# The expert stage rewritten: normalisation scaled on ScalarE, results evicted in runs of four

## The chip, the core and the metric

The kernel runs on one core of one Trainium2 chip. The metric is device time in microseconds (us) from start to end of one launch; lower is better.

The engines are named as the profile names them: PE is TensorE (PEld its weight load), DVE is VectorE, ACT is ScalarE, POOL is GpSimd, SP is the engine whose queue issues all DMAs of this kernel. PSUM is used as eight banks of 512 float32 columns.

## What is computed

Sixteen sequences of 512 tokens with 256 channels (`x`). First four layers of an RWKV block (time mixing with a scan, channel mixing with a 1024-wide squared ReLU), which the change leaves alone. Then a mixture of experts on top of it:

```python
x = x + layers(layernorm(x))
y = layernorm(x)
# 32 experts x 4 sets; groups of g = 32 tokens; d = 256, f = 32
logits = einsum('bntd,des->bntes', y, Wc) + bc + tie
perm = (logits == max(logits, over t))              # one token of a group per expert and set
permuted = einsum('bntd,bntes->bnesd', y, perm)
inner = relu(einsum('bnesd,esdf->bnesf', permuted, W1) + b1)
result = einsum('bnesf,esdf->bnesd', inner, W2) + b2
x = x + einsum('bnesd,bntes->bntd', result, perm)
```

All arrays are float32.

## The kernel before

The program has two parts, one after the other. `layers` writes its result to `x_mem` in DRAM. `experts`, which alone is changed, works on two chunks of eight sequences (`CHUNKS` = 2, `CH` = 8). Every engine has a program of its own, written out by hand; the order on each engine is the order of the code, and engines wait for each other by semaphores. On PE, ACT and DVE one hardware loop (`Fori`) runs over the two chunks; SP's program is written out for both.

A chunk goes through four stages, which the texts name as follows.

- **Gather**, for each sequence `s`. DVE's `norm(s)` adds the two loaded inputs (`x_mem` into `xa`, `x_in` into `xi`) and takes mean and variance (four BATCH_NORM_STATS2, four aggregates); POOL raises the variance to the power of minus a half; DVE then writes the normalised rows over `xi` with four TENSOR_SCALARs (subtract mean, multiply). PE transposes them (`transpose_norm`), ACT copies them out (`channels`), PE makes `logits`, DVE's `choose` makes the 0/1 matrix `perm`, PE and ACT transpose it to `pT` (`transpose_perm`, `perm_rows`), and PE's `gather(s, 0)` and `gather(s, 1)` multiply rows by `pT`, each into banks 4 to 7. Of each four banks ACT copies three and DVE one into `perm_x`. A gather waits for both copies of the gather before it. The normalisation runs two sequences ahead.
- **Up**: W1 on `perm_x`, DVE's ReLU into `inner`. `inner` and `xi` are the same memory.
- **Down**: W2 on `inner`. One group `q` is two experts, four sets and both channel halves, 16 groups in a chunk. Its 16 results of 128 columns lie in four banks, and 16 instructions (eight on ACT, eight on DVE) move them to `res_t`, each adding its bias, with 1 KB from element to element in SBUF. Group `q` waits until group `q - 2` is moved.
- **Back**, for 32 tiles `t` of 128 tokens: PE transposes `res_t`, ACT and DVE copy (`res`), PE multiplies by `perm` (the combine), DVE's `add(t)` adds it onto the stored rows of `x1_mem`, which SP has loaded again into `xa` (`fetch_x1`), four sequences at a time, and SP stores `out`.

SP's `weights` loads W1 and W2 in parts of 1 MB into the two halves of `ring`. In chunk 0, SP loads the next chunk's rows (`fetch`) one by one as `out` of a sequence is stored.

## Time and profile before

| | |
|---|---|
| time before, median of 3 runs | 3389.13 us (3386.26 to 3391.37) |
| the profiled execution's own time | 3387.58 us |
| its span, first to last instruction | 3385.4 us |
| PE busy | 3142.1 us (93%) |
| DVE busy | 2903.9 us (86%) |
| ACT busy | 1645.5 us (49%) |
| POOL busy | 175.4 us (5%) |
| data moved by DMA | 141.36 MB |
| mean granted TensorE clock | 0.964 |

The span begins with `layers`; the expert stage starts at about 2958 us, when SP issues its first load, and takes the last 427 us. A busy share is an average over the whole span, so the stage has to be read by itself, in windows. The granted clock is given as a share of 2.4 GHz. In the rows a timeline line is: start in us, length in us, engine, source line, operation, output and input with their shapes, count, and in brackets the idle time before and what ended it.

### The profile page before, as it was taken

Reading aid. Unit: us, or ns where it says so; the run is one execution under the profiler, and the core shown is the slowest. Engines: PE = TensorE matmul, PEld = TensorE weight load, DVE = VectorE, ACT = ScalarE, POOL = GpSimd, SP = SyncE. Lnnn points to the kernel's source line nnn. Section 1 sums busy time; section 2 is a strip of 40 time slices with the busy share of each in tenths; the row PEclk is TensorE's granted clock in tenths of the full one; section 3 lists DMA queues with packets and bytes.
Section 4 is the critical chain, followed back from the end, with each engine's and each line's share of the span. In section 5 each row is a group of like instructions: output and inputs, shape, how many; then the busy total and the mean of one; then the engine's idle time right before and its main releaser. Section 6 shows DMA issues by size and latency. Waiting matters only on the chain. (4 is left out here: it accounts for less than half of the span.)

```text
span 3385.4 us, 45883 instructions
## 1 busy us (share of the span) xinstructions
PE 3142.1 (93%) x16128; PEld 2387.8 (71%) x16128; DVE 2903.9 (86%) x5347; ACT 1645.5 (49%) x2006; POOL 175.4 (5%) x119
## 2 busy tenths in 40 slices
PE   2899999999999999999999999999999999867768
PEld 1676777677777777777777777777777777646456
DVE  7999999998888888888888889889888888366667
ACT  1444544454555555555555555555555555335245
POOL 1101001100000000000000000000000000000000
PEclk8999999999999999999999999999999999977898
DMA  2000000001100000011000000010000000053443
GB/s 76 11 15 25 25 19 19 25 25 53 33 23 19 25 25 25 25 50 40 25 25 25 25 25 25 28 46 34 19 25 25 25 25 13 24 173 135 142 138 113
DMA packets 116107, 141.36 MB, mean 42 GB/s; under 512 B 4400, under 2 KB 111280, under 8 KB 112944
## 3 DMA queue, kind: packets, MB, share of 16 engines
q1 hardware_dynamic: 116016, 140.14, 12.6%
q8 instruction: 57, 0.93, 0.1%
q14 instruction: 34, 0.28, 0.0%
HBM read 89.80 MB, written 50.33 MB: 41 GB/s over the span
## 5 line engine op out<-in xcount | busy, mean ns | idle before, releaser
L283 PE MATMUL pair<-wcv_w,kf 128*128 128x256 f32 x4096 | 905.1, 379 | 3.7 <-ACT kf L382 3.7
L283 PEld LDWEIGHTS pair<-wcv_w,kf 128*128 128x128 f32 x4096 | 773.2, 190 | 133.4 <-issue 34.1
L275 PE MATMUL pair<-xk_hi,wck_w_hi 128*128 128x512 f32 x1024 | 411.5, 402 | 5.3 <-DVE xk_lo L598 5.3
L275 PE MATMUL pair<-xk_hi,wck_w_lo 128*128 128x512 f32 x1024 | 399.5, 390 | 0.0
L275 PE MATMUL pair<-xk_lo,wck_w_hi 128*128 128x512 f32 x1024 | 399.4, 390 | 0.0
L283 PE MATMUL pair<-wo_w,rw 128*128 128x256 f32 x1024 | 261.5, 414 | 63.6 <-DVE rw L641 63.6
L371 ACT ACTIVATE h<-pair,par 128x512 f32<-128x512 f32 x256 | 185.2, 774 | 264.9 <-PE pair L293 259.4
L415 ACT ACTIVATE th<-pair 128x1024 f32<-128x1024 f32 x64 | 65.5, 1024 | 501.0 <-PE pair L266 501.0
L398 ACT ACTIVATE v_sb<-pair 128x1024 f32<-128x1024 f32 x64 | 65.5, 1023 | 474.2 <-PE pair L266 474.2
L283 PEld LDWEIGHTS pair<-wo_w,rw 128*128 128x128 f32 x1024 | 213.2, 210 | 105.5 <-issue 70.0
L382 ACT ACTIVATE kf<-kf 128x1024 f32<-128x1024 f32 x256 | 271.1, 1059 | 8.1
L380 ACT ACTIVATE kf<-pair 128x1024 f32<-128x1024 f32 x256 | 257.7, 1006 | 3.8 <-PE pair L275 3.8
L524 DVE TENSOR_TENSOR xd<-h 128x1024 f32<-128x1024 f32 x128 | 156.4, 1222 | 96.9 <-ACT h L371 96.9
L266 PE MATMUL pair<-k_x,kvr_w 128*128 128x512 f32 x512 | 232.0, 596 | 4.4 <-DVE k_x L529 4.4
L283 PE MATMUL pair<-wcr_w,xd 128*128 128x256 f32 x1024 | 231.7, 379 | 2.3 <-issue 2.3
L266 PE MATMUL pair<-r_x,kvr_w 128*128 128x512 f32 x512 | 230.4, 592 | 0.3 <-DVE y L568 0.2
L266 PE MATMUL pair<-v_x,kvr_w 128*128 128x512 f32 x512 | 230.2, 592 | 0.0
L275 PEld LDWEIGHTS pair<-xk_hi,wck_w_hi 128*128 128x128 f32 x1024 | 192.9, 188 | 45.2 <-issue 5.7
L448 POOL TENSOR_TENSOR rstd<-ve,eps_pow 128x8 f32<-128x8 f32 x65 | 106.3, 1636 | 2272.2 <-DVE ve L476 2272.2
L275 PEld LDWEIGHTS pair<-xk_hi,wck_w_lo 128*128 128x128 f32 x1024 | 192.6, 188 | 40.6
L275 PEld LDWEIGHTS pair<-xk_lo,wck_w_hi 128*128 128x128 f32 x1024 | 192.8, 188 | 39.6
L283 PEld LDWEIGHTS pair<-wcr_w,xd 128*128 128x128 f32 x1024 | 189.7, 190 | 26.1 <-issue 2.9
(104 smaller groups left out, 4921.4 us busy)
## 6 DMA issues: line engine op xcount, KB each, us to landing
x_mem<-x SPq DMA_DIRECT2D x64, 512.0 KB, 2.9
x<-x_mem SPq DMA_DIRECT2D x48, 512.0 KB, 3.9
xa<-x_mem SPq DMA_DIRECT2D x32, 512.0 KB, 3.9
ring<-w_in SPq DMA_DIRECT2D x16, 1024.0 KB, 4.8
x<-x_in SPq DMA_DIRECT2D x16, 512.0 KB, 3.9
inner<-x_in SPq DMA_DIRECT2D x16, 512.0 KB, 5.4
x_mem<-xa SPq DMA_DIRECT2D x16, 512.0 KB, 6.3
out<-xa SPq DMA_DIRECT2D x16, 512.0 KB, 3.0
```

Source lines behind the costliest of these rows:

```text
L266: last = pe.matmul(pair[:, m, :], w[:, cb, m * P:(m + 1) * P], inp[:, cb, :], start=cb == 0, stop=cb == CB - 1)
L275: last = pe.matmul(pair[:, j, :], w[a][:, cb, m * P:(m + 1) * P], inp[b][:, cb, :], start=cb == 0 and a + b == 0, stop=cb == CB - 1 and (a ...
L283: last = pe.matmul(pair[:, t // 2, (t % 2) * C:(t % 2 + 1) * C], inp[:, b, t * P:(t + 1) * P], w[:, b, :], start=b == 0, stop=b == nb - 1)
L371: last = act.activation(h[a][:, cb, 1:], pair[:, cb, :], ACT.Identity, bias=col(bi, n, cb), scale=col(wi, n, cb))
L380: act.activation(wide, flat(pairs[(j + 3) % 4]), ACT.Relu).then_inc(relu_done, 1)
L382: act.activation(wide, wide, ACT.Square).then_inc(squared, 1)
L398: act.activation(v_sb[:], pairs[1][:], ACT.Identity).then_inc(v_copied, 1)
L415: act.activation(th[:], pairs[0][:], ACT.Tanh, scale=0.5).then_inc(th_ready, 1)
L448: pool.tensor_tensor(rstd[:], ve[:], eps_pow[:], ALU.pow).then_inc(rs, 1)
L524: dve.tensor_tensor(xd[a][:], h[a][:, :, 1:], h[a][:, :, 0:T], ALU.subtract).then_inc(ds_[a], 1)
```

## The change

- The four TENSOR_SCALARs that write the normalised rows leave DVE. DVE computes `shift` = -mean x rstd (`norm_shift`), and ACT writes rows x rstd + shift with four ACTIVATEs, which take scale and bias from SBUF (`scale`), two sequences ahead and ahead of `perm_rows`.
- All four banks of a gather are copied by ACT; DVE copies none.
- Down: a group `q` is now four experts (`RUN`) and one channel half. The bias is a matmul of its own (`b2` against columns of the identity, 512 result columns per set), onto which the four experts accumulate with a column step of four. One instruction of 512 elements moves a bank, in runs of four neighbouring elements; two on ACT and two on DVE per group. Still 16 groups. The (expert, set) pairs are ordered set-major, in the inputs too.
- The stored rows come back into `ring` (`xo`), so they are loaded only when the down stage is over; `xa` and `xi` are then free, and SP queues the next chunk's four fetches at once.
- Within the back stage of chunk 0 DVE takes the statistics of the next chunk's first two sequences (at `t` = 16 and 28) and ACT scales them (at 19 and 31).
- ACT's and DVE's chunk loops are written out; PE keeps its loop. POOL's power also waits until ACT has used the `rstd` before.

```diff
-        b2 = sb("b2", [P, CB, ES])
+        b2 = sb("b2", [P, C])
         st, mv = sb("st_e", [P, TT, 6]), sb("mv_e", [P, TT, 2])
-        ve, rstd = sb("ve_e", [P, TT]), sb("rstd_e", [P, TT])
+        ve, rstd, shift = sb("ve_e", [P, TT]), sb("rstd_e", [P, TT]), sb("shift_e", [P, TT])
...
+        xo = ring[:].rearrange("p b (r t c) -> p (b r) t c", t=TT, c=C)
...
-        C1 = E_ // 2
+        RUN = 4
+        C1 = CB * E_ // RUN
+
+        def results(q, s):
+            es = E_ * s + RUN * (q // CB)
+            return res_t[:, :, q % CB, es:es + RUN]
         TD = CH * TT
...
-                sp.dma_start(xa[:, s % ROWS], dram_rows(x1_mem, n)).then_inc(xr_loaded, 16)
+                sp.dma_start(xo[:, s % ROWS], dram_rows(x1_mem, n)).then_inc(xr_loaded, 16)
...
-                    weights(w1_in, c, 0, 0)
-                    weights(w1_in, c, 1, 1)
+                weights(w1_in, c, 0, 0)
+                weights(w1_in, c, 1, 1)
...
                 sp.wait_ge(x1_stored, 16 * (CH * c + CH))
+                sp.wait_ge(w2d, C1 * (c + 1))
                 for s in range(ROWS):
                     fetch_x1(c, s)
                 if c + 1 < CHUNKS:
-                    sp.wait_ge(w2d, C1 * (c + 1))
-                    weights(w1_in, c + 1, 0, 0)
-                    weights(w1_in, c + 1, 1, 1)
+                    for s in range(ROWS):
+                        fetch(c + 1, s)
                 for s in range(CH):
                     n = CH * c + s
                     sp.wait_ge(fin, TT * n + TT)
                     if n:
                         sp.wait_ge(stored, 16 * n)
-                    sp.dma_start(dram_rows(out, n), xa[:, s % ROWS]).then_inc(stored, 16)
+                    sp.dma_start(dram_rows(out, n), xo[:, s % ROWS]).then_inc(stored, 16)
                     if s + ROWS < CH:
                         sp.wait_ge(stored, 16 * n + 16)
                         fetch_x1(c, s + ROWS)
-                    elif c + 1 < CHUNKS:
-                        sp.wait_ge(stored, 16 * n + 16)
-                        fetch(c + 1, s + ROWS - CH)
...
-            with pool.Fori(0, SEQS) as n:
+            pool.wait_ge(var, 1)
+            pool.tensor_tensor(rstd[:], ve[:], eps_pow[:, 0:TT], ALU.pow).then_inc(rs, 1)
+            with pool.Fori(1, SEQS) as n:
                 pool.wait_ge(var, n + 1)
+                pool.wait_ge(xn, n)
                 pool.tensor_tensor(rstd[:], ve[:], eps_pow[:, 0:TT], ALU.pow).then_inc(rs, 1)
 
...
-                    pe.wait_ge(gat_dve, 2 * CH * c + k)
...
-                                                 perm_x[:, cb, e * S_ + s, :], start=cb == 0, stop=cb == CB - 1,
+                                                 perm_x[:, cb, E_ * s + e, :], start=cb == 0, stop=cb == CB - 1,
...
-                        pe.wait_ge(inn, E_ * c + E_ - 8 * (1 - q))
+                        pe.wait_ge(inn, E_ * c + (E_ if q else 4))
                     else:
                         pe.wait_ge(res_act, C1 * c + q - 1)
                         pe.wait_ge(res_dve, C1 * c + q - 1)
-                    for j in range(2):
-                        e = 2 * q + j
-                        pe.wait_ge(inn, E_ * c + e + 1)
-                        for cb in range(CB):
-                            for s in range(S_):
-                                last = pe.matmul(banks[4 * (q % 2) + s][:, (CB * j + cb) * NG:(CB * j + cb + 1) * NG],
-                                                 w2[EF * s:EF * s + EF, (e // OCT) % 2, e % OCT, cb * P:(cb + 1) * P],
-                                                 inner[EF * s:EF * s + EF, e, :], start=True, stop=True,
-                                                 tile_position=(EF * s, 0))
+                    cb = q % CB
+                    e = RUN * (q // CB)
+                    for s in range(S_):
+                        pick = ident[EF * s:EF * s + EF, EF * s + e:EF * s + e + RUN]
+                        pe.matmul(banks[4 * cb + s][:].rearrange("p (n j) -> p n j", j=RUN),
+                                  b2[EF * s:EF * s + EF, cb * P:(cb + 1) * P],
+                                  pick.unsqueeze(1).to_broadcast([EF, NG, RUN]), start=True, stop=False, tile_position=(EF * s, 0))
+                    for j in range(RUN):
+                        for s in range(S_):
+                            last = pe.matmul(banks[4 * cb + s][:, j::RUN],
+                                             w2[EF * s:EF * s + EF, (e // OCT) % 2, (e + j) % OCT, cb * P:(cb + 1) * P],
+                                             inner[EF * s:EF * s + EF, e + j, :], start=False, stop=j == RUN - 1,
+                                             tile_position=(EF * s, 0))
                     last.then_inc(w2d, 1)
 
...
-            with act.Fori(0, CHUNKS) as c:
+            def scale(n):
+                slot_n = n % CH % ROWS
+                act.wait_ge(shifts, n + 1)
+                for t in range(TT):
+                    last = act.activation(xi[:, slot_n, t, :], xa[:, slot_n, t, :], ACT.Identity,
+                                          bias=shift[:, t:t + 1], scale=rstd[:, t:t + 1])
+                last.then_inc(xn, 1)
+
+            scale(0)
+            scale(1)
+            for c in range(CHUNKS):
                 act.wait_ge(chunk_free, c + 1)
 
...
-                        for g in range(GT - 1):
+                        for g in range(GT):
                             n0 = TD * g + TT * s
                             last = act.activation(perm_x[:, r, :, n0:n0 + TT],
                                                   banks[4 + g][:].rearrange("p (es t) -> p es t", t=TT), ACT.Identity)
                         last.then_inc(gat_act, 1)
+                    if s + 2 < CH:
+                        scale(CH * c + s + 2)
                     if s + 1 < CH:
                         perm_rows(s + 1)
...
-                        for j in range(2):
-                            es = (2 * q + j) * S_ + s
-                            for cb in range(CB):
-                                last = act.activation(res_t[:, :, cb, es], banks[4 * (q % 2) + s][:, (CB * j + cb) * NG:(CB * j + cb + 1) * NG],
-                                                      ACT.Identity, bias=b2[:, cb, es:es + 1])
+                        last = act.activation(results(q, s), banks[4 * (q % CB) + s][:].rearrange("p (n j) -> p n j", j=RUN), ACT.Identity)
...
+                    if c + 1 < CHUNKS and t in (TD // 2 + 3, TD - 1):
+                        scale(CH * (c + 1) + t // (TD - 1))
...
+            def norm_stats(n):
+                slot_n = n % CH % ROWS
+                dve.wait_ge(xo_loaded, 32 * n + 32)
+                xs, xw = xa[:, slot_n], xi[:, slot_n]
+                dve.tensor_tensor(xs, xs, xw, ALU.add).then_inc(x1_done, 1)
+                dve.wait_ge(x1_done, n + 1)
+                for t in range(TT):
+                    last = dve.bn_stats(st[:, t, :], xs[:, t, :])
+                last.then_inc(stats, 1)
+                dve.wait_ge(stats, n + 1)
+                for t in range(TT):
+                    last = dve.bn_aggr(mv[:, t, :], st[:, t, :])
+                last.then_inc(aggr, 1)
+                dve.wait_ge(aggr, n + 1)
+                dve.tensor_scalar(ve[:], mv[:, :, 1], EPS, None, ALU.add).then_inc(var, 1)
+
+            def norm_shift(n):
+                dve.wait_ge(rs, n + 1)
+                if n:
+                    dve.wait_ge(xn, n)
+                dve.scalar_tensor_tensor(shift[:], mv[:, :, 0], -1.0, rstd[:], ALU.mult, ALU.mult).then_inc(shifts, 1)
...
-            with dve.Fori(0, CHUNKS) as c:
-                def norm(s):
-                    n = CH * c + s
...
-                    held(dve, spare[:], x1_done, n + 1)
...
-                    for t in range(TT):
-                        last = dve.tensor_scalar(xw[:, t, :], xs[:, t, :], mv[:, t, 0:1], rstd[:, t:t + 1],
-                                                 ALU.subtract, ALU.mult)
-                    last.then_inc(xn, 1)
...
-                norm(0)
-                choose(0)
-                norm(1)
+            for n in range(2):
+                norm_stats(n)
+                norm_shift(n)
+            for c in range(CHUNKS):
+                choose(CH * c)
                 for s in range(CH):
                     if s + 2 < CH:
-                        norm(s + 2)
-                    for r in range(2):
-                        dve.wait_ge(gat, 2 * (CH * c + s) + r + 1)
-                        for g in range(GT - 1, GT):
-                            n0 = TD * g + TT * s
-                            last = dve.tensor_copy(perm_x[:, r, :, n0:n0 + TT],
-                                                   banks[4 + g][:].rearrange("p (es t) -> p es t", t=TT))
-                        last.then_inc(gat_dve, 1)
-                        if r == 0 and s + 1 < CH:
-                            choose(s + 1)
+                        norm_stats(CH * c + s + 2)
+                    if s + 1 < CH:
+                        choose(CH * c + s + 1)
+                    if s + 2 < CH:
+                        norm_shift(CH * c + s + 2)
 
...
-                        for j in range(2):
-                            es = (2 * q + j) * S_ + s
-                            for cb in range(CB):
-                                last = dve.tensor_scalar(res_t[:, :, cb, es], banks[4 * (q % 2) + s][:, (CB * j + cb) * NG:(CB * j + cb + 1) * NG],
-                                                         b2[:, cb, es:es + 1], None, ALU.add)
+                        last = dve.tensor_copy(results(q, s), banks[4 * (q % CB) + s][:].rearrange("p (n j) -> p n j", j=RUN))
                     last.then_inc(res_dve, 1)
...
-                    xs = xa[:, (t // TT) % ROWS, t % TT, :]
+                    xs = xo[:, (t // TT) % ROWS, t % TT, :]
...
+                    if c + 1 < CHUNKS and t in (TD // 2, TD - 4):
+                        norm_stats(CH * (c + 1) + t // (TD - 4))
+                    if c + 1 < CHUNKS and t in (TD // 2 + 2, TD - 2):
+                        norm_shift(CH * (c + 1) + t // (TD - 2))
...
-        "b2_in": a["L0_ffn_b2"].reshape(ES, CB, P).transpose(2, 1, 0),
+        "b2_in": a["L0_ffn_b2"].transpose(1, 0, 2).reshape(ES, C),
```

`choose` is as before, with the sequence's number as its argument, and `C1` is 16 in both kernels.

On ACT, in the gather stage, from one sequence's `perm_rows` to the next one's. Before (L955 is `perm_rows`, L948 `channels`, L966 the gather's copies; L944 and L963 are the sequencer's own):

```order
L955 ACTIVATE work<-bank 128x512
L944 REGISTER_ALU
L948 ACTIVATE work<-bank 128x512 x2
L963 REGISTER_ALU
L966 ACTIVATE big<-bank 128x128x4 x3
L963 REGISTER_ALU
L966 ACTIVATE big<-bank 128x128x4 x3
L954 ISA
L955 ACTIVATE work<-bank 128x512
```

The same place in the changed kernel (L975 is `perm_rows`, L968 `channels`, L986 the copies, L953 `scale`):

```order
L975 ACTIVATE work<-bank 128x512
L968 ACTIVATE work<-bank 128x512 x2
L986 ACTIVATE big<-bank 128x128x4 x8
L953 ACTIVATE inner<-xa,shift_e,rstd_e 128x256 x4
L975 ACTIVATE work<-bank 128x512
```

Two copies and four scales are new between one `perm_rows` and the next.

On SP, from the end of the up and down stages' weight loads to the second store of `out` in chunk 0. Before (L759 weights, L753 `fetch_x1`, L797 store of `out`):

```order
L759 DMA ring<-w_in 128x2048 x6
L753 DMA xa<-x_mem 128x4x256 x4
L759 DMA ring<-w_in 128x2048 x2
L797 DMA out<-xa 128x4x256
L753 DMA xa<-x_mem 128x4x256
L797 DMA out<-xa 128x4x256
```

The same place in the changed kernel (L766 weights, L760 `fetch_x1`, L753 and L754 `fetch`, L804 store of `out`):

```order
L766 DMA ring<-w_in 128x2048 x6
L760 DMA ring<-x_mem 128x4x256 x4
L753 DMA xa<-x_mem 128x4x256
L754 DMA inner<-x_in 128x4x256
L753 DMA xa<-x_mem 128x4x256
L754 DMA inner<-x_in 128x4x256
L753 DMA xa<-x_mem 128x4x256
L754 DMA inner<-x_in 128x4x256
L753 DMA xa<-x_mem 128x4x256
L754 DMA inner<-x_in 128x4x256
L804 DMA out<-ring 128x4x256
L760 DMA ring<-x_mem 128x4x256
```

Eight loads for the next chunk now stand ahead of the first store and of the fifth `fetch_x1`, which waits for that store.

## Rows read from the trace of the kernel before

**Rows 1.** The page's first line.

```profile
span 3385.4 us, 45883 instructions
```

**Rows 2.** Windows by stage: length, busy (count) of PE, PEld, DVE, ACT, POOL, clock, DMA.

```profile
2987.87:3056.66 68.79, 48.41 (x618) 34.31 (x617) 49.28 (x129) 36.95 (x69) 6.04 (x6) 0.87 0.41 130
3076.50:3116.31 39.81, 27.48 (x512) 23.78 (x513) 37.96 (x129) 38.12 (x128) 0.00 (x0) 0.67 0.45 151
3116.31:3169.67 53.36, 53.09 (x512) 34.06 (x512) 32.91 (x63) 19.13 (x32) 0.00 (x0) 0.96 0.54 176
3169.67:3198.83 29.16, 8.30 (x24) 4.72 (x24) 13.53 (x42) 1.68 (x3) 2.01 (x2) 0.60 0.34 110
3198.83:3268.51 69.68, 49.62 (x617) 35.37 (x617) 49.27 (x129) 36.85 (x69) 6.04 (x6) 0.87 0.36 114
3288.15:3327.85 39.70, 27.45 (x512) 23.75 (x513) 37.84 (x129) 37.99 (x128) 0.00 (x0) 0.67 0.40 134
```

**Rows 3.** Timeline, DVE, one sequence of the gather stage.

```profile
2995.28 1.22 DVE L998 TENSOR_TENSOR xa<-xa,inner 128x1024 f32<-128x1024 f32 x1
...
2999.68 1.38 DVE L1011 TENSOR_SCALAR inner<-xa,mv_e,rstd_e 128x256 f32<-128x256 f32 x4 [1.12 <-POOL rstd_e L810]
...
3004.28 1.22 DVE L998 TENSOR_TENSOR xa<-xa,inner 128x1024 f32<-128x1024 f32 x1
```

**Rows 4.** Timeline, PE, the same stage.

```profile
3004.31 1.04 PE L823 MATMUL bank<-ident,inner 128*128 128x128 f32 x8
...
3005.43 1.17 PE L854 MATMUL bank<-work,inner 32*128 32x128 f32 x32
```

**Rows 5.** Timeline, ACT, a gather's copies, and two ACTIVATEs with scale and bias from SBUF.

```profile
3006.66 1.58 ACT L966 ACTIVATE big<-bank 128x512 f32<-128x512 f32 x3 [0.19 <-PE bank L854]
...
2828.40 1.45 ACT L371 ACTIVATE h<-pair,par 128x512 f32<-128x512 f32 x2 [3.31 <-PE pair L293]
```

**Rows 6.** Timeline, the down stage of chunk 0: three groups on PE, all moves on ACT.

```profile
3082.74 1.17 PE L904 MATMUL bank<-inner,ring 32*128 32x128 f32 x32 [1.05 <-ACT big L978]
...
3089.60 2.09 PE L904 MATMUL bank<-inner,ring 32*128 32x128 f32 x32 [0.19 <-ACT big L978]
...
3111.87 1.17 PE L904 MATMUL bank<-inner,ring 32*128 32x128 f32 x32 [0.78 <-ACT big L978]
...
3077.74 38.46 ACT L978 ACTIVATE big<-bank,b 128x128 f32<-128x128 f32 x128 [21.21 <-PE bank L904]
```

**Rows 7.** Timeline, DVE, the back stage: copy of tile 2, `add(1)`, copy of tile 3.

```profile
3122.03 0.69 DVE L1069 COPY work<-bank 128x512 f32<-128x512 f32 x1 [0.50 <-PE bank L919]
...
3122.64 0.41 DVE L1063 TENSOR_TENSOR xa<-xa,bank 128x256 f32<-128x256 f32 x1
...
3123.62 0.69 DVE L1069 COPY work<-bank 128x512 f32<-128x512 f32 x1 [0.57 <-PE bank L919]
```

**Rows 8.** Timeline, SP, two fetches that follow each other at once.

```profile
2965.48 0.37 SPq L746 DMA_DIRECT2D xa<-x_mem  x1
...
2970.98 0.37 SPq L746 DMA_DIRECT2D xa<-x_mem  x1
```

**Rows 9.** DMA issues of the page: count, KB each, us to landing.

```profile
xa<-x_mem SPq DMA_DIRECT2D x32, 512.0 KB, 3.9
...
ring<-w_in SPq DMA_DIRECT2D x16, 1024.0 KB, 4.8
...
out<-xa SPq DMA_DIRECT2D x16, 512.0 KB, 3.0
```

**Rows 10.** PE's loop instruction by source line (ns: least, median, most).

```profile
L858 PEldq COMPARE_BRANCH  x2: 83/1736/3389, 3169.1 to 3380.7; - x2
```

**Rows 11.** Timeline, the turn from chunk 0 to chunk 1, DVE and PE.

```profile
3176.17 1.23 DVE L998 TENSOR_TENSOR xa<-xa,inner 128x1024 f32<-128x1024 f32 x1 [5.90 <-issue]
...
3182.02 1.97 PE L823 MATMUL bank<-ident,inner 128*128 128x128 f32 x8 [12.35 <-DVE inner L1011]
...
3191.24 0.66 PE L841 MATMUL bank<-ident,perm 128*128 128x128 f32 x4 [2.29 <-DVE perm L1025]
```

More of the change, by code:

```diff
@@ L716, in experts @@
         loaded, chunk_free = sem("loaded"), sem("chunk_free")
+        shifts = sem("shifts_e")
         xo_loaded, x1_done, x1_stored = sem("xo_loaded"), sem("x1_done"), sem("x1_stored")
@@ L721, in experts @@
         gat = sem("gat")
-        gat_act, gat_dve = sem("gat_act"), sem("gat_dve")
+        gat_act = sem("gat_act")
         w_loaded, w1d, inn = sem("w_loaded"), sem("w1d"), sem("inn")
@@ L800, in _ @@
                         fetch_x1(c, s + ROWS)
-                    elif c + 1 < CHUNKS:
-                        sp.wait_ge(stored, 16 * n + 16)
-                        fetch(c + 1, s + ROWS - CH)
+                sp.wait_ge(stored, 16 * (CH * c + CH))
             sp.wait_ge(stored, 16 * SEQS)
@@ L874, in _ @@
                 pe.wait_ge(gat_act, 2 * CH * (c + 1))
-                pe.wait_ge(gat_dve, 2 * CH * (c + 1))
                 for q in range(B1):
@@ new lines, in norm_shift, with choose @@
+            def norm_shift(n):
[3 more added lines that the diff above has]
+                dve.scalar_tensor_tensor(shift[:], mv[:, :, 0], -1.0, rstd[:], ALU.mult, ALU.mult).then_inc(shifts, 1)
+            def choose(n):
+                dve.wait_ge(lgd, n + 1)
+                l3 = perm[:, n % CH, :].rearrange("p (n t) -> p n t", t=G)
+                dve.scalar_tensor_tensor(l3, banks[2][:].rearrange("p (n t) -> p n t", t=G), bct[:, 0:1],
+                                         bct[:, 1:].unsqueeze(1).to_broadcast([P, T // G, G]), ALU.add, ALU.add)\
+                   .then_inc(lgs, 1)
+                dve.wait_ge(lgs, n + 1)
+                dve.tensor_reduce(gmax[:], l3, AX.X, ALU.max).then_inc(gm, 1)
+                dve.wait_ge(gm, n + 1)
+                dve.tensor_tensor(l3, l3, gmax[:].unsqueeze(2).to_broadcast([P, T // G, G]), ALU.is_equal).then_inc(perm_ok, 1)
@@ L1106 @@
         "ident_in": np.eye(P, dtype=f),
-        "wc_in": a["L0_ffn_Wc"].reshape(CB, P, ES).transpose(1, 0, 2),
-        "bctie_in": np.concatenate([a["L0_ffn_bc"].reshape(ES, 1),
+        "wc_in": a["L0_ffn_Wc"].transpose(0, 2, 1).reshape(CB, P, ES).transpose(1, 0, 2),
+        "bctie_in": np.concatenate([a["L0_ffn_bc"].T.reshape(ES, 1),
                                     np.broadcast_to(np.linspace(0.0, 1e-6, G, dtype=f), (ES, G))], axis=1),
```

24 lines of the change are left out of this document (removed).

## The prediction

> **What bounds the kernel now.** The span is 3385.4 us [rows 1] and the profiled execution took 3387.6 us, 1.5 us under the median of the runs. The `layers` part is untouched, so only the last 427 us can move. I read windows by stage first, then, within a stage, the timeline of each engine, to see which one never waits. The windows [rows 2] show four stages with four different limits. Gather, 68.8 and 69.7 us: PE 48, DVE 49, ACT 37 us busy, none full. Down, 39.8 and 39.7 us: DVE and ACT 38 us busy each, PE granted 0.67 of its clock. Back, 53.4 us in chunk 0: PE 53.1 us, full, DVE and ACT far below. And the turn from the last combine of chunk 0 to the first gather of chunk 1, 29.2 us, in which nobody has more than 14 us of work: a chain of handovers.
>
> In the gather stage DVE sets the pace: one sequence is 9.00 us from one addition to the next, with one wait of 1.12 us for POOL and the four normalising instructions of 1.38 us inside [rows 3]. In the down stage the 128 small moves of ACT take 38.46 us without a break, 0.30 us each [rows 6], 2.4 us for a group in which PE works 1.17 us at full clock.
>
> **Gather: slower, +18.5 for both chunks.** DVE loses the POOL wait, the 1.38 us and two bank copies of about 0.6 us, and would need some 6 us. But the work goes to ACT, and into one closed chain. Follow a sequence from the end of its `scale`: PE transposes it, 1.04 us, and gathers the sequence before it, 1.17 us [rows 4]; ACT copies four banks; PE's second gather must wait for these copies, 1.17; ACT copies four again; then ACT scales the sequence after next, and PE waits for that. Three copies take 1.58 us [rows 5], one each further 0.49 (0.60 for a copy alone), so four take 2.06. `scale` is four ACTIVATEs of 256 elements with scale and bias from SBUF. The trace has none. The pair of 512 elements with both operands takes 1.45 us, so a further one at most 0.73 [rows 5], and moves of 128 elements with a bias alone go at 0.30 [rows 6]: four of ours cost between 1.2 and 2.9. 256 elements lie a third of the way, and the pair has the right operands; I take 0.47 each, 1.9.
>
> The Trainium skill (ScalarE: Activation LUTs, What ACT_TABLE_LOAD costs) gives an ACTIVATE 186 ns plus 0.833 ns an element plus 93 ns for each operand from SBUF, with 93 ns overlap. By it four would cost 2.06 us, and the stage 1 us more per chunk than by my 1.9.
>
> The sum: 1.04 + 2 x 1.17 + 2 x 2.06 + 1.9 + four handovers of 0.06 = 9.65 us, against DVE's 9.0. `choose` has its `logits` after the first gather and is done about 1 us before ACT wants the shift, so it doesn't bind. A chunk has six such sequences, then one without `scale` (7.75) and the last (6.7): 72.3 us. That is at full clock; the stage's granted clock is 0.87 [rows 2], which is half clock for a quarter of the time. Now the 3.4 us of PE lie in the chain and nothing hides them: a quarter of 8 x 3.4 is 7 us, of which I take 6.2, since the end of the stage had little of it. 78.5 us against 68.8 and 69.7: +9.7 and +8.8. The start of chunk 0 changes by less than 1 us: choosing starts later, but the second transposition need not wait for DVE.
>
> **Down: -31 for both chunks.** 16 moves of 128 elements become four of 512, in runs of four. A DVE copy of 512 is 0.69 and the next instruction starts after 0.61 [rows 7], so two are 1.30; ACT's two are 1.1 [rows 5]. PE's group has 16 matmuls of 128 columns and four of 512, in columns the same as the 32 of before, so 1.17 [rows 6]. With two sets of banks a group costs (1.17 + 1.30 + two handovers of 0.1) / 2 = 1.34 us. 16 of them and the last moves are 22.8 us. The start is as before, since the W2 load lands only then. A W2 part takes 4.8 us to land [rows 9] and four groups last 5.4, so the loads stay hidden, barely: at a pace under 1.2 us they would bind. The clock: before, PE was starved at half of its time and fell to 1.2 GHz, where a group takes 2.09 [rows 6]; now it is busy over 80% of the time, nearer to the back stage (0.96 granted) than to this one. I add 1.5 us for a short fall: 24.3, against 39.8 and 39.7, -15.5 each.
>
> Two bounds. If the 1 KB step costs by the element, a move is 4 x 0.30 = 1.2 us [rows 6], a group 2.4, and the gain is nil; if it costs nothing, a move is that of a plain copy. The gather's copies, 128 runs of four with a step of 512 bytes, take 0.60 alone like plain ones [rows 5]; that is the nearest row, and I take it. If the bias matmuls of 512 columns didn't run side by side as the small tiles do, a group would be 2.6 us and the stage 42.
>
> A rule speaks against the new form: the Trainium skill (Advanced Engine Details and Errata, Memory Cachelines) says that PSUM has lines of 8 bytes and that non-contiguous access to it slows matmuls down, and W2's results now go out with a step of four columns. The gather's matmuls of this kernel write with just this step, `[:, t::TT]`, and 32 of them take 1.17 us [rows 4], exactly what 32 contiguous ones of the same size take [rows 6]. The trace doesn't agree with the rule; by it the down stage would gain less, by the trace nothing is lost.
>
> **Back of chunk 0: +10.6.** Here SP's queue is the cost. Let T0 be the end of the last group (3113.0 before [rows 6]). Before, the first store of `out` left SP as soon as the first sequence was added. Now SP first issues four `fetch_x1` one behind another, 4 us each [rows 9], then four fetches for the next chunk, each pair 5.4 us behind the one before [rows 8]: the last is issued at T0 + 29.3. The store of `out` leaves at 30.2, shares the DMA engines with that fetch, and lands at 34 to 36 (3.0 alone), and the fifth `fetch_x1` 4 us later, at about T0 + 39. `add(16)` needs it. `add(1)` was at 3122.64 and a tile takes 1.59 us [rows 7], so `add(16)` was due at T0 + 33.5, now at T0 + 31.6, because the last moves end 1.9 us sooner. DVE has half a microsecond of slack per tile, so PE stands about 7 us. The first statistics (3.3 us, at tile 16) fall into this wait. The second, at tile 28, don't: 3.3 - 0.6 = 2.7 us. `scale` at tile 19 takes 1.9 us where ACT is idle 1.0: +0.9. In chunk 1 there are no fetches, and the back stage keeps its length.
>
> **The turn: -14.2.** Statistics and scaling of sequence 8 are done in advance, so its transposes wait only for PE itself. PE's loop branch takes 3.39 us [rows 10], which was hidden; it now ends 2.9 us after the last combine and is exposed. From the first transposes to the end of L841 is 9.88 us [rows 11], the chain is the same, then the transposes of sequence 9, 1.97: first gather 14.9 us after the combine, against 29.16. DVE's 5.90 us without any wait before its first instruction [rows 11] go as well, as its loop is written out. The Trainium skill (Runtime: NRT & Kernel Launch, Instruction fetch mechanics) says that a taken branch out of the fetched window costs a fetch; both rows agree with it.
>
> **Sum.** 18.5 - 31 + 10.6 - 14.2 = -16.1 us on 3387.6, so 3371.5; with the 1.5 us to the median, 3373.
>
> **Rivals.**
> 1. My forecast, about -8 to -27 us: 0.55.
> 2. The gather chain doesn't bind (hand-overs overlap more, `scale` near 1.2 us, clock high) and the stall of PE in the back stage is short. For it: DVE drops to 6 us. Against: each link waits for the one before by code. Without the 18.5 it is -35, 3354: 0.17.
> 3. Gains and losses cancel within 7 us, by a down stage of some 29 us with all costs as above: 0.13.
> 4. Slower: the down stage stays at 1.2 GHz. A group is then 2.09 + handover, 2.2 us, the stage 36.6, the gain 3 each, and the sum is 18.5 - 6 + 10.6 - 14.2 = +9, 3398. It decides from a pace of 1.8 us a group on. For it: this very stage fell to 1.2 GHz after about 10 us. Against: PE's busy share goes from a half to over 80%. With the write step or the serial bias matmuls the result would be like it: 0.15.
>
> **Range.** Below, rival 2 reaches to 3350, above, rival 4 to 3398; the forecast alone is 3362 to 3381. A measurement of this kernel tells from no change about 0.2%, 6.8 us. Faster 0.72, same 0.13, slower 0.15.
>
> **What would show it.** Right: the moves of `big` in the down stage near 0.6 us, 24 us for the stage, ACT the last awaited in the gather stage at 9.6 us a sequence, DVE's addition at tile 16 waiting for a DMA for some 7 us, PE's first transposes of chunk 1 some 3 us after the last combine. Wrong: a move over 1 us, a granted clock near 0.5 in the down stage, or a gather stage as long as before.

## The result and the profile after

The changed kernel takes 3395.0 us (median of 15 runs, 3390.2 to 3396.7), the one before 3386.2 us on the same chip (15 runs). The medians are 8.8 us apart. The ratio is 1.0022, with an interval of 1.0014 to 1.0030: slower by 0.2%, where 3373 us was forecast. The profiled execution took 3392.9 us, 5.4 more than that of before; it lay 2.1 us under its median and the one of before 1.4 us over, so the lengths below add up to less than the medians show.

The windows by stage, in the order of [rows 2] (gather, down, back of chunk 0, turn, gather and down of chunk 1):

```profile
2985.83:3070.58 84.75, 56.63 (x617) 39.21 (x617) 31.14 (x81) 55.67 (x109) 6.04 (x6) 0.78 0.33 104
3091.05:3121.03 29.98, 28.49 (x640) 21.93 (x641) 20.79 (x33) 17.38 (x32) 0.00 (x0) 1.00 0.32 109
3121.03:3184.75 63.72, 52.54 (x512) 33.36 (x512) 38.82 (x85) 22.03 (x38) 2.01 (x2) 0.95 0.60 190
3184.75:3199.36 14.61, 7.58 (x25) 4.50 (x24) 4.72 (x9) 2.81 (x6) 0.00 (x0) 0.72 0.53 168
3199.36:3284.58 85.22, 57.08 (x617) 39.79 (x617) 31.78 (x84) 55.68 (x109) 6.04 (x6) 0.78 0.32 102
3305.90:3335.92 30.02, 28.49 (x640) 21.93 (x641) 20.80 (x33) 17.37 (x32) 0.00 (x0) 1.00 0.31 109
```

Against [rows 2] the gather stages grew by 16.0 and 15.5 us, although DVE lost 18 us of work in each; the down stages lost 9.8 and 9.7; the back stage of chunk 0 grew by 10.4; the turn lost 14.6. That is +7.8. All the rest gives -2.3 (the part before the first gather -2.0, the up stages +2.3, the back stage of chunk 1 with the end of the program -2.6), and the sum is the difference of the spans, 5.5 us.

PE and ACT in the gather stage of chunk 0 (as [rows 4, 5]), one sequence and the start of the next:

```profile
3006.53 1.70 PE L831 MATMUL bank<-ident,inner 128*128 128x128 f32 x8 [2.27 <-ACT inner L953]
3008.15 2.09 PE L861 MATMUL bank<-work,inner 32*128 32x128 f32 x32
3010.17 2.02 PE L840 MATMUL bank<-work,wc 128*128 128x512 f32 x4
3012.43 1.17 PE L861 MATMUL bank<-work,inner 32*128 32x128 f32 x32 [0.24 <-ACT big L986]
3014.48 0.66 PE L849 MATMUL bank<-ident,perm 128*128 128x128 f32 x4 [0.88 <-DVE perm L1042]
3017.73 1.97 PE L831 MATMUL bank<-ident,inner 128*128 128x128 f32 x8 [2.59 <-ACT inner L953]
```

```profile
3010.31 2.06 ACT L986 ACTIVATE big<-bank 128x512 f32<-128x512 f32 x4 [0.97 <-PE bank L861]
3013.67 2.06 ACT L986 ACTIVATE big<-bank 128x512 f32<-128x512 f32 x4 [1.29 <-PE bank L861]
3015.59 2.08 ACT L953 ACTIVATE inner<-xa,shift_e,rstd_e 128x256 f32<-128x256 f32 x4
```

The reader sees the closed chain that the prediction drew: transposes, gather, four copies, gather, four copies, scale, and again. It takes 11.20 us here, 11.80 and 12.24 for the sequences around it, and 11.4 on average over the six sequences of the stage that have a `scale`. PE stands 2.3 to 2.6 us for `scale` in each of them, and the transposes behind that wait run in 1.70 and 1.97 us here (1.26 to 1.97 in the stage) instead of 1.04 [rows 4], the gather behind them in 2.09 instead of 1.17.

The down stage on PE and DVE (as [rows 6]):

```profile
3092.91 1.04 PE L909 MATMUL bank<-ident,b 32*128 32x512 f32 x8
3093.77 1.07 PE L914 MATMUL bank<-inner,ring 32*128 32x128 f32 x32
3094.66 1.07 PE L909 MATMUL bank<-ident,b 32*128 32x512 f32 x8
```

```profile
3093.15 1.29 DVE L1067 COPY big<-bank 128x512 f32<-128x512 f32 x2 [1.94 <-PE bank L914]
3094.90 1.29 DVE L1067 COPY big<-bank 128x512 f32<-128x512 f32 x2 [0.46 <-PE bank L914]
```

A group takes 1.75 us (3092.91 to 3094.66), 0.86 to the four bias matmuls (L909) and 0.89 to the results. DVE waits 0.46 us in each group: PE is the bound, at a clock of 1.00.

The back stage of chunk 0, DVE and then SP:

```profile
3159.81 0.42 DVE L1075 TENSOR_TENSOR ring<-ring,bank 128x256 f32<-128x256 f32 x1 [8.02 <-DMA ring<-x_mem]
```

```profile
3148.39 0.50 SPq L754 DMA_DIRECT2D inner<-x_in  x1
3148.94 0.50 SPq L804 DMA_DIRECT2D out<-ring  x1
3155.43 0.37 SPq L760 DMA_DIRECT2D ring<-x_mem  x1
```

The last fetch for the next chunk leaves SP just ahead of the first store, the fifth `fetch_x1` waits for that store until 3155.43, and `add(16)`, the first line, waits 8.02 us for that load.

The turn on PE (as [rows 11]), and its loop branch (as [rows 10]):

```profile
3188.25 1.96 PE L831 MATMUL bank<-ident,inner 128*128 128x128 f32 x8 [3.50 <-issue]
```

```profile
L865 PEldq COMPARE_BRANCH  x2: 83/1928/3774, 3184.2 to 3386.8; - x2
```

### The profile page after: what moved, and what is told of

Read it like the earlier page. It is cut to its first block and busy times, and to the rows that moved or that the text cites. A ratio compares the mean times of both kernels' runs of the same rounds, so it can differ in the third digit from the quotient of the medians.

```text
span 3390.9 us, 45658 instructions
## 1 busy us (share of the span) xinstructions
PE 3159.3 (93%) x16384; PEld 2393.0 (71%) x16384; DVE 2829.2 (83%) x5043; ACT 1650.1 (49%) x1910; POOL 175.4 (5%) x119
## 3 DMA queue, kind: packets, MB, share of 16 engines
q1 hardware_dynamic: 116016, 140.14, 12.6%
## 5 line engine op out<-in xcount | busy, mean ns | idle before, releaser
L283 PE MATMUL pair<-wo_w,rw 128*128 128x256 f32 x1024 | 258.0, 410 | 64.9 <-DVE rw L641 64.9
L415 ACT ACTIVATE th<-pair 128x1024 f32<-128x1024 f32 x64 | 65.6, 1024 | 498.5 <-PE pair L266 498.5
L275 PEld LDWEIGHTS pair<-xk_lo,wck_w_hi 128*128 128x128 f32 x1024 | 193.0, 188 | 39.8
```

The lines of the kernel that those rows point to most:

```text
L275: last = pe.matmul(pair[:, j, :], w[a][:, cb, m * P:(m + 1) * P], inp[b][:, cb, :], start=cb == 0 and a + b == 0, stop=cb == CB - 1 and (a ...
L283: last = pe.matmul(pair[:, t // 2, (t % 2) * C:(t % 2 + 1) * C], inp[:, b, t * P:(t + 1) * P], w[:, b, :], start=b == 0, stop=b == nb - 1)
L415: act.activation(th[:], pairs[0][:], ACT.Tanh, scale=0.5).then_inc(th_ready, 1)
```

## The experiments

Times of the experiments are medians of four to ten runs; the ratio is to the kernel before, run on the same chip (3385.4 to 3387.0 us). Unless said otherwise an edit is made to the changed kernel. The lengths in us, from the timelines of one execution each (gather and down in both chunks, back and turn of chunk 0):

| run | time | ratio (interval) | gather | down | back 0 | turn |
|---|---|---|---|---|---|---|
| before | 3386.2 | | 68.8, 69.7 | 39.8, 39.7 | 53.4 | 29.2 |
| changed | 3395.0 | 1.0022 (1.0014-1.0030) | 84.8, 85.2 | 30.0, 30.0 | 63.7 | 14.6 |
| 1 normalisation on DVE | 3345.8 | 0.9872 (0.9856-0.9889) | 61.9, 62.4 | 30.0, 30.0 | 66.6 | 13.7 |
| 2 PE kept busy | 3375.6 | 0.9961 (0.9946-0.9975) | 72.2, 73.1 | 30.0, 30.0 | 63.8 | 17.4 |
| 3 no bias | 3382.5 | 0.9983 (0.9973-0.9992) | 85.0, 83.8 | 23.9, 23.9 | 64.9 | 14.9 |
| 4 SP's order | 3384.8 | 0.9993 (0.9983-1.0002) | 83.3, 83.9 | 30.0, 30.0 | 55.0 | 15.2 |
| 5 = 1 and 4 | 3336.9 | 0.9853 (0.9836-0.9869) | 62.0, 63.1 | 30.0, 30.0 | 55.6 | 15.5 |
| 6 scale between copies | 3349.1 | 0.9888 (0.9871-0.9904) | 62.3, 62.1 | 30.0, 30.0 | 65.3 | 14.0 |
| 7 before, scaling on ACT | 3401.6 | 1.0043 (1.0027-1.0060) | 76.4, 76.4 | 39.7, 39.7 | 53.5 | 25.0 |
| 8 = 5, half the bias matmuls | 3337.7 | 0.9853 (0.9837-0.9869) | 62.4, 63.3 | 30.0, 30.0 | 55.6 | 17.4 |
| 9 = 4, 6 and split copies | 3338.0 | 0.9859 (0.9843-0.9875) | 62.6, 61.4 | 30.0, 30.0 | 55.0 | 15.2 |
| 10 = 9, PE's loop out | 3340.5 | 0.9865 (0.9848-0.9881) | 61.2, 66.0 | 30.0, 30.0 | 55.0 | 9.5 |
| 11 = 10, spread statistics | 3340.5 | 0.9863 (0.9846-0.9879) | 62.1, 65.6 | 30.0, 31.5 | 51.3 | 9.8 |
| 12 = 5, spread statistics | 3335.7 | 0.9849 (0.9835-0.9862) | 62.5, 63.2 | 30.0, 30.0 | 51.3 | 16.5 |

The first load of the expert stage was issued between 2958.3 and 2962.1 us in these executions, although the code ahead of it is the same in all. A difference of 2 to 4 us between two kernels can therefore lie ahead of the stage, and the lengths by stage tell more than the times.

The first four each take one suspected cost away.

**1. Normalisation back on DVE**, in the same places; `scale` is gone from ACT:

```diff
...
-                dve.scalar_tensor_tensor(shift[:], mv[:, :, 0], -1.0, rstd[:], ALU.mult, ALU.mult).then_inc(shifts, 1)
+                slot_n = n % CH % ROWS
+                for t in range(TT):
+                    last = dve.tensor_scalar(xi[:, slot_n, t, :], xa[:, slot_n, t, :], mv[:, t, 0:1], rstd[:, t:t + 1],
+                                             ALU.subtract, ALU.mult)
+                last.then_inc(xn, 1)
```

> The changed kernel with one part undone: DVE again writes the normalised rows with four TENSOR_SCALARs (at the place where it computed the shift), ACT scales nothing. Theory A (the scaling on ACT lengthens a closed chain of PE and ACT, and PE then idles and falls to 1.2 GHz at each sequence): the chain loses 1.96 us per sequence and PE's waits, so a gather stage falls from 85 us to 66 to 72 us and the kernel ends 26 to 38 us before the changed one, near 3361. Theory B (the four-bank copies on ACT are what costs, the scaling is covered): the stage stays above 80 us.

The stage fell further than theory A expected: 22.8 us in each chunk, to some 62, which is 7 us shorter than before the change. The kernel takes 49 us less than the changed one. So all of the gather's loss, and more, is the normalisation on ACT.

**2. PE kept busy while it waits for `scale`**, by 16 transposes of the identity into a bank that is free then:

```diff
-                pe.wait_ge(xn, n + 1)
                 if s:
                     pe.wait_ge(xT, n)
+                    for _ in range(16):
+                        pe.transpose(banks[0][:, 0:P], ident[:], ident[:])
+                pe.wait_ge(xn, n + 1)
```

> The changed kernel with work added: before each transposition of a sequence but the first of a chunk, PE makes 16 transposes of the identity into bank 0, which nobody reads, while it waits for ACT's scaling. Theory A1 (the gather stage is 85 us rather than 75 because PE, idle before each sequence, is granted 1.2 GHz just in the transposes and the first gather, 1.85 us a sequence in the chain): the granted clock rises from 0.78 to above 0.9, a sequence takes 9.7 to 10.3 us instead of 11.5, the stage 74 to 79 us, the kernel 12 to 22 us faster than the changed one. Theory A2 (the clock plays no part, the chain is simply longer): the stage keeps 85 us or grows by up to 15 us.

The window of the gather stage, and PE over one sequence:

```profile
2991.21:3063.38 72.17, 53.87 (x714) 39.03 (x714) 30.78 (x77) 55.72 (x109) 5.04 (x5) 0.99 0.36 115
```

```profile
3009.55 1.09 PE L833 MATMUL bank<-ident,inner 128*128 128x128 f32 x8 [0.74 <-ACT inner L955]
3010.57 1.17 PE L863 MATMUL bank<-work,inner 32*128 32x128 f32 x32
...
3016.58 1.91 PE L829 MATMUL bank<-ident 128*128 128x128 f32 x16
3019.23 1.09 PE L833 MATMUL bank<-ident,inner 128*128 128x128 f32 x8 [0.74 <-ACT inner L955]
```

ACT and DVE do what they did, the granted clock goes from 0.78 to 0.99, and the stage loses 12.6 and 12.1 us. The chain at full clock is 9.68 us from transposes to transposes; the prediction's sum at full clock was 9.65. What was missing is the clock alone. The added transposes cost some 2 us ahead of the first gather and 2.8 in the turn, so the kernel gains 19.4 us of the 24.7.

**3. The bias left out of the down stage** (the output lacks `b2`):

```diff
-                    for s in range(S_):
-                        pick = ident[EF * s:EF * s + EF, EF * s + e:EF * s + e + RUN]
-                        pe.matmul(banks[4 * cb + s][:].rearrange("p (n j) -> p n j", j=RUN),
-                                  b2[EF * s:EF * s + EF, cb * P:(cb + 1) * P],
-                                  pick.unsqueeze(1).to_broadcast([EF, NG, RUN]), start=True, stop=False, tile_position=(EF * s, 0))
...
-                                             inner[EF * s:EF * s + EF, e + j, :], start=False, stop=j == RUN - 1,
+                                             inner[EF * s:EF * s + EF, e + j, :], start=True, stop=True,
```

> The changed kernel without the four bias matmuls per group of the down stage; the bias b2 is left out, so the output is another. Theory C (a group is 1.76 us because the bias matmuls take 0.87 us of PE, a term that was left out by a miscount): a group falls to the pace of DVE's two moves, 1.3 us, or to that of the W2 loads (4.8 us for four groups), the stage from 30.0 to 21 to 24 us, the kernel 12 to 18 us faster than the changed one. Theory D (the column step of four slows W2's matmuls): the group stays above 1.6 us.

The stage takes 23.9 us, 6.1 less, close to the 24.3 forecast for the whole of it; the kernel takes 12.5 us less. PE runs two groups (64 records) in 2.67 us:

```profile
3093.86 2.07 PE L909 MATMUL bank<-inner,ring 32*128 32x128 f32 x64 [0.99 <-DMA ring<-w_in]
3096.53 2.37 PE L909 MATMUL bank<-inner,ring 32*128 32x128 f32 x64 [0.61 <-DVE big L1062]
```

The pace 1.34 is that of the prediction, with DVE as the releaser. The results still go out with a step of four columns and 1 KB apart in SBUF here, and neither step shows a cost: the pace is the one that was worked out from contiguous copies and matmuls.

**4. SP's order**: the next chunk's fetches one by one, each behind a `fetch_x1`:

```diff
-                if c + 1 < CHUNKS:
-                    for s in range(ROWS):
-                        fetch(c + 1, s)
...
                         fetch_x1(c, s + ROWS)
+                        if c + 1 < CHUNKS:
+                            fetch(c + 1, s)
```

> The changed kernel with another order on SP in chunk 0: each of the four fetches for the next chunk is issued after the out store and the fetch_x1 of a sequence, not all four ahead of the first store. If the 8 us of DVE's wait at tile 16 come from SP's queue, they go: the back stage of chunk 0 falls from 63.7 to 55.5 to 57 us and the kernel ends 6 to 8 us before the changed one. If the wait is only moved (the DMAs share the engines), less than 3 us.

`add(16)`, which had waited 8.02 us, now waits for nothing:

```profile
3148.68 0.41 DVE L1074 TENSOR_TENSOR ring<-ring,bank 128x256 f32<-128x256 f32 x1
```

The stall is gone, 8.8 us of the stage with it, and the kernel is 10.2 us under the changed one: level with the one before.

**5. Experiments 1 and 4 together.**

> The changed kernel with both repairs: normalised rows written by DVE and SP's fetches after the stores. If the two costs are independent the gains add: gather 62 us, back stage of chunk 0 58 us (66.6 with the first repair alone, less 8.8), the kernel 8 to 9 us below the first repair alone, near 3337. If the earlier fetches hide something in the stage that the first repair needs, less than 4 us.

The gains add: 3336.9 us, 1.5% below the kernel before. A sequence now takes 7.84 us, the waits of PE that the profile lists in it are for DVE and under 1 us each, and the stage's granted clock is 0.97:

```profile
3004.99 1.09 PE L830 MATMUL bank<-ident,inner 128*128 128x128 f32 x8 [0.64 <-DVE inner L1016]
...
3011.53 0.66 PE L848 MATMUL bank<-ident,perm 128*128 128x128 f32 x4 [0.99 <-DVE perm L1029]
```

**6. `scale` stays on ACT, but stands between the two gathers' copies**, and DVE computes the shift ahead of `choose`:

```diff
-                    if s + 2 < CH:
-                        scale(CH * c + s + 2)
+                        if r == 0 and s + 2 < CH:
+                            scale(CH * c + s + 2)
...
                         norm_stats(CH * c + s + 2)
+                        norm_shift(CH * c + s + 2)
                     if s + 1 < CH:
                         choose(CH * c + s + 1)
-                    if s + 2 < CH:
-                        norm_shift(CH * c + s + 2)
```

> The changed kernel with ACT's scaling moved, not removed: DVE computes the shift before it chooses, and ACT scales between the copies of a sequence's first and second gather, while PE does the second gather. If the place in the chain is what costs (PE waits for the scaling and falls to half clock), a sequence goes from 11.5 to 9 to 10 us and the stage from 85 to 70 to 77 us. If it is the sheer amount of work on ACT, the stage stays above 82 us.

```profile
3006.46 2.08 ACT L953 ACTIVATE inner<-xa,shift_e,rstd_e 128x256 f32<-128x256 f32 x4
3008.43 2.06 ACT L986 ACTIVATE big<-bank 128x512 f32<-128x512 f32 x4
...
3009.17 1.04 PE L831 MATMUL bank<-ident,inner 128*128 128x128 f32 x8
```

The same instructions of the same length, 54.4 us of ACT in the window against 55.7, and the stage falls from 85 to 62 us. `scale` fills ACT's wait for PE's second gather, and PE's transposes no longer wait for it. It was the place of `scale` in the chain that cost, not the work on ACT.

**7. The kernel before, with only the scaling moved to ACT** (behind the second gather's copies; `rstd` and `shift` in two buffers; the loops of ACT, DVE and POOL written out).

> The kernel before with one part of the change alone: ACT scales (with rstd and shift in two buffers, ACT's and DVE's and POOL's loops written out), everything else as before, DVE still copies the fourth bank. By the chain as it was measured (1.04 + 1.17 + 1.58 + 1.17 + 1.58 + 1.96 + handovers at full clock, and 1.85 us for PE at half clock in the transposes and first gather) a sequence takes 10.7 us, the gather stage 76 to 81 us instead of 69 to 70, and the kernel is 14 to 22 us slower than before, less up to 6 us for the written-out loops. If freeing DVE, the engine that set the pace, is worth more than the chain costs, the stage is below 68 us.

This kernel is slower than the one before by 0.43%, 14.6 us. The gather stages grew by 7.6 and 6.7 us, with a granted clock of 0.81 and a sequence of 10.28 us:

```profile
3009.77 1.97 PE L825 MATMUL bank<-ident,inner 128*128 128x128 f32 x8 [1.79 <-ACT inner L945]
...
3020.05 1.97 PE L825 MATMUL bank<-ident,inner 128*128 128x128 f32 x8 [1.79 <-ACT inner L945]
```

So the loss needs neither ACT's fourth copy nor the new order of DVE.

**8. Experiment 5 with half the bias matmuls**: DVE adds the bias of its two sets itself, with a TENSOR_TENSOR in place of the copy.

> Both repairs, and half of the bias matmuls gone: the two sets that DVE moves get their bias in the move (TENSOR_TENSOR with a broadcast bias, from a second layout of b2, one load more at the start), only ACT's two sets keep the bias matmul. PE's group falls from 1.76 to 1.32 us, DVE's two moves stay at 1.30: the down stage from 30.0 to 23 to 26 us, the kernel 9 to 13 us below the one with both repairs, near 3327. If the add makes DVE's move dearer than 0.69, the stage stays above 27.

The stage didn't change: 29.98 us. DVE's instruction takes the same time as the copy,

```profile
3094.54 1.29 DVE L1056 TENSOR_TENSOR big<-bank,b2t 128x512 f32<-128x512 f32 x2 [0.47 <-PE bank L914]
```

but two bias matmuls take what four took, 0.87 us from the first of them to the results behind them, and a group still takes 1.76:

```profile
3085.46 0.63 PE L909 MATMUL bank<-ident,b 32*128 32x512 f32 x2
...
3086.33 1.08 PE L914 MATMUL bank<-inner,ring 32*128 32x128 f32 x28
3087.22 0.65 PE L909 MATMUL bank<-ident,b 32*128 32x512 f32 x2
```

The four sets lie side by side in PE's rows, and the time is that of the columns of one of them.

**9 to 12. The best of both orders.** Experiment 9 joins the orders of 4 and 6 and gives the fourth bank of a gather back to DVE. The edit does so for both gathers of a sequence: ACT keeps six copies and DVE has two, where the expectation speaks of seven and one.

> The changed kernel with three edits together: ScalarE's scaling stands between the two halves of its copies of the next choice, the store of an output is issued behind the next fetch (the order that took the stall out of the back stage of chunk 0), and VectorE copies the fourth bank of the second half of each choice again, which leaves ScalarE seven copies of one bank in a sequence and VectorE one. If ScalarE's line of work sets the sequence, it falls from 7.8 us to about 7.0, the gather stage from 62 to about 56, and the kernel comes near 3325. The rival: VectorE, which also adds the shift, makes the choice and the statistics, becomes the bound at 7.1 us or over, and the gather stage stays at 61 or more; then the kernel is at 3336 to 3340, as with the normalisation on VectorE and the new order of transfers.

```profile
3016.67 1.22 DVE L1016 TENSOR_TENSOR xa<-xa,inner 128x1024 f32<-128x1024 f32 x1
...
3021.07 0.16 DVE L1032 SCALAR_TENSOR_TENSOR shift_e<-mv_e,rstd_e 128x4 f32<-128x4 f32 x1 [1.12 <-POOL rstd_e L817]
3021.15 0.69 DVE L1059 COPY big<-bank 128x512 f32<-128x512 f32 x1
...
3023.86 0.69 DVE L1059 COPY big<-bank 128x512 f32<-128x512 f32 x1
3024.46 1.22 DVE L1016 TENSOR_TENSOR xa<-xa,inner 128x1024 f32<-128x1024 f32 x1
```

The rival holds for this split: from one addition to the next DVE takes 7.79 us here and waits only for POOL's power, 1.12 us. (The sequence before it took 8.41, with another 0.53 us of waiting for PE's logits.) With one copy on DVE instead of two it would have some 0.6 us less to do, an estimate from the starts of these lines; that kernel was not run.

Experiment 10 also writes PE's loop out.

> The kernel of the split copies with TensorE's loop over the chunks written out in full instead of a branch back. If the branch of about 3.5 us lies on the path between the chunks, that stretch goes from 14 to 15 us to 11 to 12 and the kernel is 3 us shorter than that one. The rival: the longer code is fetched as late as the branch was, or another engine's branch (VectorE's was 5.9 us before) ends last, and nothing changes.

The turn lost 5.7 us, more than expected, and nothing was won: the gather and up stages of chunk 1 took back 4.7 and 3.7. DVE now waits 3.11 us for the rows of a sequence, and PE then 4.28 us for DVE:

```profile
3182.83 1.22 DVE L1016 TENSOR_TENSOR xa<-xa,inner 128x1024 f32<-128x1024 f32 x1 [3.11 <-DMA inner<-x_in]
...
3188.15 2.09 PE L861 MATMUL bank<-work,inner 32*128 32x128 f32 x32 [4.28 <-DVE big L1059]
```

SP issues the fetches of chunk 1 at 3176.9 and 3184.3 here, at 3175.9 and 3184.2 in experiment 9: PE came sooner, the transfers did not.

Experiment 11 is 10 with the statistics spread.

> The kernel with TensorE's loop written out, and with the statistics of the next chunk's first two sequences spread in pieces of seven over 14 steps of the back stage of chunk 0, where they stood whole at two steps. That stage takes 55.6 us with the new order of transfers and the same stage of chunk 1, which has no statistics, 51.3. If the two whole blocks of statistics make TensorE wait, the stage comes to 52 to 53 and the kernel is 2 to 4 us shorter. The rival: VectorE has no slack in any step, the same work costs the same wherever it stands, and the stage stays at 55 to 56.

The back stage takes 51.3 us, as in chunk 1: the two whole blocks had cost 3.7. The kernel's time did not move; PE's first matmul of the down stage of chunk 1 now waits 2.5 us for its weights.

Experiment 12 is 5 with the normalisation of the next chunk spread in the same way; PE keeps its loop.

> The kernel with the normalisation on VectorE and the new order of transfers, TensorE's loop kept, and the next chunk's first two sequences spread over the back stage of chunk 0: their additions and statistics in pieces of seven over tiles 13 to 26, their normalised rows one by one at tiles 20 to 23 and 27 to 30. The back stage then needs 51.3 us instead of 55.6, as in the run that had the pieces on ScalarE's version. If the time between the stages isn't given back, the kernel is 4 us shorter than 3336.9, so 3332 to 3333. The rival: chunk 1 is fed by transfers that follow each other and don't come sooner, as where the loop was written out: then 3 to 4 us come back in the gather and up stages of chunk 1 as waits for rows or weights, and the kernel stays at 3336 to 3338.

The back stage lost its 4.3 us, but the median only 1.2, less than the spread of the runs. In the profiled execution 1.0 us went into the turn and 1.9 lay ahead of the first gather. The turn is longer since PE stood 5.5 us for no visible reason at its branch, 3.5 in experiment 5:

```profile
3154.16 1.97 PE L830 MATMUL bank<-ident,inner 128*128 128x128 f32 x8 [5.52 <-issue]
```

Experiment 8 has 5.37 there. What lengthens this wait stays open.

## Why the prediction was wrong

The forecast was -16.1 us, the four terms measured +7.8, 23.9 apart. Two of the four terms hold the miss.

**Gather: +18.5 forecast, +31.5 measured.** The mechanism, the chain through `scale`, and its length at full clock were right (9.65 against 9.68 in experiment 2), and so were the copies (2.06). `scale` took 2.08 where I took 1.9, and the sum was still met since `scale` starts 0.14 us before the recorded end of the last copy in experiment 2; the Trainium skill's 2.06 (ScalarE: Activation LUTs, What ACT_TABLE_LOAD costs) was nearer, and this trace agrees with it. The step that failed is "That is at full clock; the stage's granted clock is 0.87 [rows 2], which is half clock for a quarter of the time". I took the clock of the kernel before for the changed one, and spread the slow time evenly over PE's work. But the change itself made PE stand still before each sequence, the clock fell to 0.78, and the half-speed stretch lay where nothing hides it: on the transposes and the gather right behind the wait, 1.70 + 2.09 us for 1.04 + 1.17, and in some sequences on the logits as well (3.10 for 1.98). Experiment 2 takes 12.6 us off the stage of chunk 0 without touching ACT. The forecast had 6.2 us for the clock, and the difference, 6.4, accounts for the 6.3 us by which the stage came out longer than 78.5.

**Down: -31 forecast, -19.5 measured.** The moves came as forecast, at 1.29 and 1.09 us a pair, the clock stayed up (1.00, so rival 4 is out), and the steps in PSUM and SBUF show no cost. The step that failed is "PE's group has 16 matmuls of 128 columns and four of 512, in columns the same as the 32 of before". A group of before had 16 matmuls, not 32: two experts, four sets, two halves; the profile writes each float32 matmul as two records, so the x32 of [rows 6] was 16. The bias came on top of them. It costs 0.86 us a group, so PE's group takes 1.75 us and binds, where 1.34 was forecast by taking turns. Without the bias matmuls (experiment 3) the stage is 23.9, within 0.4 of the forecast. A part of that is luck: the 1.5 us that I had added for a fall of the clock weren't needed at a clock of 1.00, and one group in the middle of the stage came some 1.4 us late. That they run side by side was right, and experiment 8 shows the other face of it: leaving two of four out saves nothing.

On the step in PSUM the Trainium skill (Advanced Engine Details and Errata, Memory Cachelines) expects slower matmuls; this trace does not agree at this size: the 32 records of L914 take 1.07 to 1.10 us, the 32 contiguous ones of before took 1.17 [rows 6].

**Back of chunk 0: +10.6 forecast, +10.4 measured.** The first store left SP at 3148.94, 29.4 us after the last group (30.2 forecast), and the fifth load landed 40 us after it (39). Experiment 4 shows the cause: with the order changed, 8.8 us go. Experiments 11 and 12 show that 3.7 to 4.3 us of the stage are the two blocks of normalisation work. These are more than the 7 and 3.6 us of the forecast, and the total fits by luck, for something else went the other way: with both costs gone the stage takes 51.3 us at a clock of 1.00, 2.1 less than before. The back stage of before began behind a down stage that was granted 0.67 [rows 2], and its own first 4.7 us were granted 0.51 (25 matmul records); the first 5.0 us of the changed one were granted 1.00 (48 records). The same gain is in chunk 1, 2.6 us, where I had written that the back stage keeps its length.

**Turn: -14.2 forecast, -14.6 measured**, PE's branch exposed with 3.50 us. By experiment 10 this exposed branch was no reserve: without it the gather and up stages of chunk 1 take 8.3 us more. The trace has waits for transfers there; no run takes these away, so this cause is read from the trace and not shown.

Rival 2 (a gather chain that does not bind) was the farthest from the truth at its place; rival 4 gave nearly the right total for the wrong reason. The chance of 0.15 for slower was too small: the clock's cost in the chain was the one term with no bound from above, and the gather stage at half clock throughout, 3.4 us more a sequence, would have shown that the sum's sign hung on it.

## What to carry to other kernels

When work moves to an idle engine, look at whose wait ends on its last instruction: the same four ACTIVATEs cost 22 us a stage at the end of the chain and nothing between two copies that waited for PE anyway (62 us, as with the work on DVE). A new wait in front of PE is to be priced with the clock that it may bring: for the upper bound take the half-clock durations for the matmuls behind it, not the average of the stage before. It works the other way too: here a down stage that no longer starved PE handed the next stage full clock. And check a count of matmuls against the code before sizing by records.

## What the runs showed of the hardware that was not expected

- With a wait of 2.3 to 2.6 us for `scale` in each sequence of 11 to 12 us, beside waits of some 1 us for `choose`, the gather stage's granted clock was 0.78; 16 small transposes in the long wait brought 0.99. With 1.79 us (experiment 7) it was 0.81, with none over 1 us in the steady sequences (experiment 5) 0.97.
- Two float32 matmuls of 512 columns in two of PE's four row groups take what four take in four, 0.87 us.
- DVE adds a bias that is broadcast from SBUF onto 512 elements of PSUM in the time of a copy (1.29 us a pair).
- The same loop branch of PE kept it from its next matmul for 3.2 to 3.6 us in eight kernels and 5.4 to 5.5 in two (experiments 8 and 12) that differ from experiment 5 only on other engines or in the down stage.
